# Decoder layer on one core: the grid's keys and values move out of the batch loop into a stage of their own

**Trace summary.** How to read it: one execution, slowest core, us unless ns; L and a number is a source line. 1 busy time by engine, 2 the same in 40 slices (tenths; PEclk the granted TensorE clock), 3 DMA queues, 4 the chain that set the end, 5 groups by cost and what they waited for, 6 DMA issues and landing times. The chain is left out here.

```text
span 2920.4 us, 66037 instructions
## 1 busy us (share of the span) xinstructions
PE 2639.5 (90%) x18368; PEld 2034.7 (70%) x18368; DVE 1658.7 (57%) x6379; ACT 1787.8 (61%) x4892; POOL 1658.8 (57%) x1641
## 2 busy tenths in 40 slices
PE   3999999999999999999999999999999999959930
PEld 2777777777777777777777777777777777649920
DVE  2455555655555565656555655555565656545546
ACT  2666666666666666666666666666666666636623
POOL 1556666666666666666666666666666666510057
PEclk8999999999999999999999999999999999969965
DMA  6011001110101110011001100101110010023246
GB/s 218 24 31 34 25 26 33 33 33 29 32 25 32 33 32 30 29 31 32 23 24 31 31 31 27 30 24 31 31 31 30 26 30 18 12 112 130 94 140 220
DMA packets 67917, 137.91 MB, mean 47 GB/s; under 512 B 9031, under 2 KB 17618, under 8 KB 65440
## 3 DMA queue, kind: packets, MB, share of 16 engines
q1 hardware_dynamic: 61728, 125.00, 13.2%
q0 software_dynamic: 6144, 12.37, 1.4%
HBM read 108.20 MB, written 33.55 MB: 49 GB/s over the span
## 5 line engine op out<-in xcount | busy, mean ns | idle before, releaser
L998 POOL TENSOR_SCALAR prob<-prob,inv_total 128x333 f32<-128x333 f32 x512 | 593.3, 1159 | 727.6 <-DVE inv_total L751 727.2
L745 DVE CUSTOM_DVE_ANT_0 masked<-score,mask_add 128x333 f32<-128x333 f32 x1024 | 475.9, 502 | 512.8 <-PE score L425 497.9
L628 ACT ACTIVATE prob<-masked,low 128x333 f32<-128x333 f32 x1024 | 576.4, 565 | 252.7 <-DVE low L745 252.7
L635 ACT ACTIVATE prob_t<-prt 128x384 f32<-128x384 f32 x1024 | 474.5, 490 | 96.9 <-PE prt L453 78.2
L453 PE MATMUL prt<-consts,prob 128*128 128x128 f32 x3072 | 475.9, 278 | 1.6 <-POOL prob L998 1.6
L453 PEld LDWEIGHTS prt<-consts,prob 128*128 128x128 f32 x3072 | 345.3, 145 | 101.4 <-issue 77.2
L467 PE MATMUL score<-prob_t,v_s 128*64 128x256 f32 (+1 forms) x3072 | 388.8, 388 | 0.7 <-ACT prob_t L635 0.7
L425 PE MATMUL score<-k_s,q_s 64*128 64x333 f32 x2048 | 356.1, 466 | 0.0
L761 DVE TENSOR_TENSOR o_t_lo<-score,o_t_hi 128x256 fp32r<-128x256 f32 x256 | 107.7, 421 | 379.2 <-ACT o_t_hi L641 379.2
L467 PEld LDWEIGHTS score<-prob_t,v_s 128*64 128x64 f32 (+1 forms) x3072 | 198.2, 136 | 156.1 <-issue 73.0
L963 POOL TENSOR_SCALAR mask_add<-mask_in 128x1024 bf16<-128x1024 uint8 x256 | 272.5, 1064 | 21.6
(11 more groups left out here) (173 smaller groups left out, 6131.4 us busy)
## 6 DMA issues: line engine op xcount, KB each, us to landing
mask_in<-in_mask SPq DMA_DIRECT2D x128, 256.0 KB, 2.8
f_t_in<-in_f_t SPq DMA_DIRECT2D x32, 333.0 KB, 2.9
x_t_in<-in_x_t SPq DMA_DIRECT2D x32, 256.0 KB, 2.9
x_in<-in_x SPq DMA_DIRECT2D x32, 256.0 KB, 3.0
x_dram<-x SPq DMA_DIRECT2D x32, 256.0 KB, 2.1
wi_in<-in_wi SPq DMA_DIRECT2D x8, 1024.0 KB, 6.1
wo_in<-in_wo_e SPq DMA_DIRECT2D x8, 1024.0 KB, 8.4
base<-x_dram SPq DMA_DIRECT2D x32, 256.0 KB, 3.5
```

The source lines that it names most:

```text
L628: act.activation(prob[:, m, 0:NK], masked[:, m, :], ACT.Exp, bias=low[:, c:c + 1], scale=-1.0, accum_out=total[:, c:c + 1]).then_inc(prob_ ...
L635: act.activation(prob_t[:, i, :, t * P:t * P + P], prt[m % 2][:, 0:PW].rearrange("p (k q) -> p k q", k=3), ACT.Copy).then_inc(prob_t_ready, 1)
L745: dve.tensor_tensor_reduce(masked[:, m, :], score[m][:, 0:NK], mask_add[:, c % (4 * RING), :], -SCALE, 3e38, ALU.add, ALU.min, low[:, c:c ...
L998: pool.tensor_scalar(prob[:, m, 0:NK], prob[:, m, 0:NK], inv_total[:, c:c + 1], None, ALU.mult).then_inc(pool_weighted, 1)
```

**Starting point.**

| what | value |
|---|---|
| median of 3 runs | 2920.88 us (2919.8 to 2923.02) |
| profiled execution, its time and its span | 2922.24 us, 2920.4 us |
| busy share of the span: TensorE, VectorE, ScalarE, GpSimd | 90%, 57%, 61%, 57% |
| stretch from 1000 to 1080 us, busy: TensorE, VectorE, ScalarE, GpSimd | 77.57, 47.38, 51.59, 49.00 us |
| granted TensorE clock in that stretch | 1.00 |
| instructions of the grid's values on TensorE (`wgv`) | 256, four for each half of a batch |
| instructions of the grid's keys on TensorE (`wgk`) | 1024, four for each pair of heads of a batch |

**Reference program.**

```python
k  = keys @ Wk.T + bk             # 256 side tokens
gk = key_grid @ Wgk.T + bgk       # 77 grid tokens
k_new = concatenate([k, gk], axis=1)
v  = values @ Wv.T + bv
gv = key_grid @ Wgv.T + bgv
v_new = concatenate([v, gv], axis=1)
q = queries @ Wq.T + bq
att = einsum('bhqd,bhdk->bhqk', q, k_new) * scale
att[..., :nk] = where(attention_mask, -inf, att[..., :nk])
att = softmax(att)
out = einsum('bhqk,bhkd->bhqd', att, v_new)
return out @ Wo.T + bo
```

**Modification.** A stage `prepare` runs ahead of the batch loop. It loads and splits all weights, and computes the grid's keys and values of all batches, 6 batches (462 tokens) at a time, as three fp32r products; the results go to DRAM. In the loop, transfers put them into `k_s` and `v_s`. The biases of the side tokens' keys and values are folded away: a bias on all keys cancels in the softmax, so grid keys get `bgk - bk`; grid values get `bgv - bv`, and `bv` times the output weights is added to `bo`. With that GpSimd's additions of the value biases go as well.

```diff
+GROUP = 6 * G
+GROUPS = [(c, min(GROUP, B * G - c)) for c in range(0, B * G, GROUP)]
+def prepare(nc, io, consts, weights, gk_dram, gv_dram):
...
+            def products(out, lhs, rhs):
+                for k in range(KC):
+                    for i, (x, y) in enumerate(((0, 0), (0, 1), (1, 0))):
+                        mm = pe.matmul(out, lhs[x][:, k], rhs[y][:, k], start=(k == 0 and i == 0),
+                                       stop=(k == KC - 1 and i == 2))
+                return mm
...
+            for g in range(len(GROUPS)):
+                pe.wait_ge(ctx_split, g + 1)
+                if g == 0:
+                    pe.wait_ge(stage_split, KC)
+                for j in range(PAIRS):
+                    keys(PAIRS * g + j, g, j)
+                    if g == 0 and j == 0:
+                        pe.wait_ge(stage_split, first)
+                    if done < len(tiles) and tiles[done][0] == g:
+                        _, t, rows, _, i = tiles[done]
+                        values(done, g, t, rows, i)
+                        done += 1
+            pe.wait_ge(stage_split, len(stages))
...
+            for j in range(PAIRS):
+                for i, w in enumerate(weights.wo):
+                    mm = pe.matmul(gv_ps[0][:, 0:C], bv_rows[:, j, :], w[:, j, :].bitcast(F32), start=(j == 0 and i == 0),
+                                   stop=(j == PAIRS - 1 and i == 1))
...
+            def load_grid_keys(b, j):
+                wait(sp, score_full, STEPS * b + 4 * (j - RING) + 4)
+                stand(sp, sp_stood)
+                sp.dma_start(k_s[:, j % RING, S:NK], gk_dram[j][:, bass.ds(b * G, G)]).then_inc(gk_loaded[j % RING], 16)
+            def load_grid_values(b, i):
+                wait(sp, out_full, PAIRS * b - (0 if i else PAIRS // 2))
+                stand(sp, sp_stood)
+                cols = slice(i * 512, i * 512 + 512)
+                sp.dma_start(v_s[0:G, 2, cols], gv_dram[bass.ds(b * G, G), cols]).then_inc(gv_loaded[i], 16)
...
 def scores(p, j):
+                pe.wait_ge(gk_loaded[j % RING], 16 * (PAIRS // RING * p + j // RING + 1))
...
 def keys(b, j):
-                multiply(proj[:, 0:S], part(wk, f), f_t, KC)
-                multiply(proj[:, S:NK], wgk[:, :, f], g_t, KC).then_inc(k_full, 1)
+                multiply(proj[:, 0:S], part(wk, f), f_t, KC).then_inc(k_full, 1)
...
 def values(b, n, ps):
-                if t < 2:
-                    mm = multiply(ps[:, :], part(f_t, slice(t * P, t * P + P)), part(wv, cols), KC)
-                else:
-                    mm = multiply(ps[0:G, :], g_t, wgv[:, :, cols], KC)
-                mm.then_inc(v_full, 1)
+                multiply(ps[:, :], part(f_t, slice(t * P, t * P + P)), part(wv, cols), KC).then_inc(v_full, 1)
...
 ScalarE's keys(b, j):
-                for n, cols in ((1, slice(0, S)), (2, slice(S, NK))):
-                    last = act.activation(k_s[:, j % RING, cols], proj[:, cols], ACT.Identity,
-                                          bias=col_bias[:, n, j:j + 1])
-                last.then_inc(k_ready, 1)
+                act.activation(k_s[:, j % RING, 0:S], proj[:, 0:S], ACT.Copy).then_inc(k_ready, 1)
...
 GpSimd:
-            def values(b, n):
-                pool.tensor_tensor(v_s[0:rows, t, cols], v_s[0:rows, t, cols], v_bias[0:rows, t // 2, cols],
-                                   ALU.add).then_inc(values_ready, 1)
```

More of the change, by code:

```diff
@@ L10 @@
 from contextlib import ExitStack
+from dataclasses import dataclass
 import concourse.bass as bass
@@ L50 @@
 RING = 2
+OUTS = 4
+GROUP = 6 * G
+GROUPS = [(c, min(GROUP, B * G - c)) for c in range(0, B * G, GROUP)]
 CHAIN = 10
 ROUTER_CHAIN = 17
+@dataclass
+class Weights:
+    wqkv: object
+    wproj: object
+    wq: object
+    wk: object
+    wv: object
+    wo: object
+    wgate: object
+    col_bias: object
+    row_bias: object
+    gk_out: object
+    gv_out: object
+    gk_stored: list
+    gv_stored: list
 def step(s):
@@ L102, in decoder_kernel, with sb, split, sems @@
         half_pow = keep.enter_context(nc.sbuf_tensor("half_pow", [P, TT], F32))
-        attention_and_router(nc, io, consts, weight, gather_at, half_pow, x2_dram, slots_dram)
+        gk_dram = dram("gk_dram", [PAIRS, P, B * G])
+        gv_dram = dram("gv_dram", [B * G, XF])
+        with ExitStack() as w:
+            def sb(name, shape, dt=F32):
+                return w.enter_context(nc.sbuf_tensor(name, shape, dt))
+            def split(name, shape):
+                return sb(name + "_hi", shape, F32R), sb(name + "_lo", shape, F32R)
+            def sems(name):
+                return [w.enter_context(nc.semaphore(f"{name}{i}")) for i in range(OUTS)]
+            weights = Weights(
+                wqkv=split("wqkv", [P, KC, 3 * C]), wproj=sb("wproj", [P, KC, C]), wq=split("wq", [P, KC, XF]),
+                wk=split("wk", [P, KC, XF]), wv=split("wv", [P, KC, XF]), wo=split("wo", [P, PAIRS, C]),
+                wgate=sb("wgate", [P, KC, E]), col_bias=sb("col_bias", [P, 3, PAIRS]),
+                row_bias=sb("row_bias", [P, 4, C]), gk_out=sb("gk_out", [P, OUTS, GROUP]),
+                gv_out=sb("gv_out", [P, OUTS, 512]), gk_stored=sems("gk_stored"), gv_stored=sems("gv_stored"))
+            prepare(nc, io, consts, weights, gk_dram, gv_dram)
+            attention_and_router(nc, io, consts, weights, weight, gather_at, half_pow, x2_dram, slots_dram, gk_dram,
+                                 gv_dram)
@@ L104, in decoder_kernel, with sb, split, sem @@
         experts(nc, io, consts, slots_dram, rows_dram)
         combine(nc, io, weight, gather_at, half_pow, x2_dram, rows_dram)
-def attention_and_router(nc, io, consts, weight, gather_at, half_pow, x2_dram, slots_dram):
+def prepare(nc, io, consts, weights, gk_dram, gv_dram):
+    with ExitStack() as ctx:
+        def sb(name, shape, dt=F32):
+            return ctx.enter_context(nc.sbuf_tensor(name, shape, dt))
+        def split(name, shape):
+            return sb(name + "_hi", shape, F32R), sb(name + "_lo", shape, F32R)
+        def sem(name):
+            return ctx.enter_context(nc.semaphore(name))
+        STAGES = 4
+        wgk = split("wgk", [P, KC, XF])
+        wgv = split("wgv", [P, KC, XF])
+        stage = sb("stage", [P, STAGES, XF])
+        ctx_in = sb("ctx_in", [P, 2, KC, GROUP])
+        ctx_t = [split(f"ctx_t{i}", [P, KC, GROUP]) for i in range(2)]
+        v_bias = sb("v_bias", [P, 2, XF])
+        gv_bias = sb("gv_bias", [P, XF])
+        gk_bias = sb("gk_bias", [P, PAIRS])
+        bv_rows = sb("bv_rows", [P, PAIRS, P])
+        gk_ps = [ctx.enter_context(nc.psum_tensor(f"gk_ps{i}", [P, 512], F32)) for i in range(OUTS)]
+        gv_ps = [ctx.enter_context(nc.psum_tensor(f"gv_ps{i}", [P, 512], F32)) for i in range(OUTS)]
+        staged = [sem(f"staged{i}") for i in range(STAGES)]
+        stage_rounded, stage_split = sem("stage_rounded"), sem("stage_split")
+        ctx_loaded = [sem(f"ctx_loaded{i}") for i in range(2)]
+        ctx_rounded, ctx_split = sem("ctx_rounded"), sem("ctx_split")
+        biases_loaded, weights_loaded, biases_ready = sem("biases_loaded"), sem("weights_loaded"), sem("biases_ready")
+        gk_full, gk_ready, gv_full, gv_ready = sem("gk_full"), sem("gk_ready"), sem("gv_full"), sem("gv_ready")
+        bv_full, bv_ready = sem("bv_full"), sem("bv_ready")
+        bo_full, bo_ready, p_stood = sem("bo_full"), sem("bo_ready"), sem("p_stood")
+        block = ctx.enter_context(nc.Block())
+        stages = []
+        for w, name in ((wgk, "wgk"), (wgv, "wgv"), (weights.wqkv, "wqkv"), (weights.wv, "wv"), (weights.wk, "wk"),
+                        (weights.wq, "wq")):
+            stages += [(io[name][:, k, :], [h[:, k, :] for h in w]) for k in range(KC)]
+        stages += [(io["wo"][:, k * 4:k * 4 + 4, :].rearrange("p j c -> p (j c)"),
+                    [h[:, k * 4:k * 4 + 4, :].rearrange("p j c -> p (j c)") for h in weights.wo]) for k in range(KC)]
+        first = 2 * KC
+        whole = ((weights.wproj, "wproj"), (weights.wgate, "wgate"), (weights.row_bias, "row_bias"))
+        n_gk, n_gv = grid_tiles()
+        def value_tiles():
+            return [(g, t, rows, c0 + t, i) for g, (c0, size) in enumerate(GROUPS) for t, rows in token_tiles(size)
+                    for i in range(2)]
+        def piece_after(n):
+            return first + n // 4 if n % 4 == 3 and first + n // 4 < len(stages) else None
+        @block.sync
+        def _(sp):
+            def load_piece(n):
+                wait(sp, stage_split, n - STAGES + 1)
+                src = stages[n][0]
+                sp.dma_start(stage[:, n % STAGES, 0:src.shape[-1]], src).then_inc(staged[n % STAGES], 16)
+            def load_group(g):
+                c0, size = GROUPS[g]
+                wait(sp, ctx_split, g - 1)
+                batches = slice(c0 // G, (c0 + size) // G)
+                for k in range(KC):
+                    sp.dma_start(ctx_in[:, g % 2, k, 0:size].rearrange("p (b n) -> p b n", n=G),
```

(196 more changed lines are left out.)

28 lines of the change are left out of this document (4 added, 24 removed).

**Estimate beforehand.** TensorE was taken to bound the batch loop, busy 77.57 of 80 us. From 2920.9 us, 203 came off (218 of products less 15 of waits) and 110 were added for the new stage: 2828 us, range 2800 to 2862.

**Effect.** Slower: a run takes 3.3% more time than it did.

The changed kernel takes 3017.05 us (median of 4; 3015.72 to 3017.66), against 2921.89 us for the kernel before on the same chip: a ratio of 1.0326, 95% interval 1.0308 to 1.0344. It is slower by 3.3%; 2828 us were predicted.

The account below looks back on a forecast made before the run.

Parts of the forecast that it names:

- What leaves TensorE there leaves the path: Batch loop: TensorE is the limit, so products removed from it shorten the run, 6.8 us a batch, 218 us over 32.
- waits in step 0: Step 0 of the batch loop: some of the 218 us comes back as waits; 15 us taken off, leaving 203.
- transfers of grid keys are hidden: Batch loop: transfers of grid keys are issued over a step ahead and should be hidden; no time was added for them.
- step 0 shrink from 8.68 to 6.5 us: Batch loop: step 0 loses 2.2 of 8.68 us; ScalarE's own work is close to the 6.5 left, so transposes may wait.
- The new stage: Ahead of the batch loop: the loop's first product starts at about 149 us instead of 39.17, 110 us later.
- three terms that led to that start: Before the loop: about 15 us loading and splitting, 118 of gapless products, 16 for folded biases, stage end and first batch load.
- The strongest way to a slower end: Stage at half pace, 240 us instead of 118, and loop gives back only 109 us: about 3044 us; slower had chance 0.06.

Follow-up runs that it names:

- run 29: Not a follow-up run: the words say that VectorE's loop body is run 29 times, with 28 jumps back; no time belongs to it.

**Why the prediction was wrong.**

**The main cause: the new stage's code moved VectorE's batch loop to a place in the instruction stream from which every jump back has to fetch code again.** The loop's body is run 29 times. At each of the 28 jumps back VectorE stands still for 3.4 us without waiting for anything that the profile shows, and in each period the instruction queue brings five packets more (166 in all against 24, of which two are the new stage's own code by estimate). One of the five arrives within each standstill. With 64 idle VectorE instructions put ahead of the loop, and nothing else altered, the packets fall to 27, the standstill is gone, and the changed kernel takes 2841.2 us instead of 3017.1. The kernel before, whose loop lay well by chance, takes 2969.0 instead of 2921.1 us once its loop is moved by 90 instructions, with 164 packets. So the change without that accident is worth -2.75% (2841.2 us against 2921.1), and with it +3.26%.

**"What leaves TensorE there leaves the path" was the step that failed.** The sum took 218 us of products off the loop, gave 15 us back for waits in step 0, and kept 203. The loop is timed by ScalarE's copy `lin_at`, one in each batch: from the first to the last it took 2409.6 us before and 2394.1 after, and what follows the last one, with the attention of the last batch, became 4.5 us shorter. So the loop gave 20 us, and about 198 came back as standstills and a lower clock where 15 were taken off. With VectorE's loop moved by the 64 idle instructions it took 2222.3 us and the rest 5.6 us less than before: 193 us, 6.1 us in each period, and 25 came back. The step was nearly right, then, as long as VectorE's start of the period was not held up. The profile of before could not show such a standstill, since it had none there; the diff showed that code was put ahead of the loop, but the prediction went through data, transfers and products only, and never asked where the loop's code would come to lie.

**Why 3.4 us cost 6.1.** The changed kernel's steady period, from one batch to the next, is 78.35 us, and 72.21 with the loop moved. Not all of the 3.4 us is added: VectorE waits at this place for the scores in any case, 1.25 us in the changed kernel with the loop moved and 1.65 us in the kernel before. So the jump adds about 2.2 us in the changed kernel and 1.7 us in the kernel before. There the period grows by just that: 79.95 us with its loop moved by 90 instructions, against 78.27. In the changed kernel it grows by 6.1, some 4 us more than was added. What differs is step 0: in the kernel before, TensorE has 1.81 us of grid values to compute while ScalarE and GpSimd catch up. The change had taken them out: TensorE stood still 1.56 and then 2.10 us, and then its granted clock fell to the 1.2 GHz level for some 6 us. Eight products whose result is not used, put in their place, brought the period down to 76.77 us; with no standstill they made it longer, 73.77 against 72.21. So the cost of the standstill with them is 3.0 us instead of 6.1. How much of the difference is the clock and how much the cover was not separated: some 6 us at half the pace are about 3 us of products, by estimate, and the clock still fell behind some jumps in the run with the eight products.

**The scores' transfers and ScalarE in step 0.** The forecast that transfers of grid keys are hidden held: in the changed kernel's page the scores have 0.0 us of idle time ahead of them. The forecast had step 0 shrink from 8.68 to 6.5 us, with transposes perhaps waiting for ScalarE's copies, 15 us in all. With the loop moved, the step taken from the trace was 6.88 us, and its transposes waited 0.24 us for GpSimd and not for ScalarE.

**The new stage** was put at 110 us by the start of the loop's first product and measured 113 (39.17 to 152.6 us). The three terms that led to that start were 15 us of loading, 118 of products and 16 behind them; the trace has about 11.5, 124 and 17. A 462-column product took 0.21 us from start to start where 0.22 was estimated, a 512-column one 0.23 where 0.24 was; but for the first 10 us they came at 0.39 to 0.43, with one wait of 2.44 us.

**With the place of the loop corrected, the sum is close:** 2828 us forecast, 2841 measured; of the missing 13 us, 10 are the loop (193 instead of 203) and 3 the stage.

**The strongest way to a slower end, as it was given,** was a new stage at half pace and a loop that gives back half, 3044 us. The time came out near it, for another reason: the stage kept close to its forecast, and the loop alone lost. A slower end had a chance of 0.06; that was too low for a change that adds much code ahead of a long loop.

**What to carry to other kernels.**

When a change adds or removes instructions ahead of a loop, look at the packets of the instruction queue and at "issue" waits of the first instruction of the loop body, before and after; if packets grow by a whole number for each jump, move the loop by some idle instructions and time again before judging the change. Where a chain of engines may be held up at one place, work for TensorE at just that place can be worth more than its own time, and taking it out can cost more than it saves. A busy share near 1 in a slice does not say that TensorE keeps its pace; read the granted clock and the distance from start to start.

**What the runs showed of the hardware that was not expected.**

- The same 307 instructions of VectorE's loop ran with no refetch when the loop began at 468 or 629 and with five 8 KB packets at each jump when it began at 557, 566 or 693. By remainder of 128 the good places are 84 and 117, the bad ones 45, 53 and 54. Where between these places the border lies was not measured, and what makes a place good is not shown. Counted from the program's first instruction, the loops with a refetch lie over three pieces of 128 instructions (557 to 863, 566 to 872, 693 to 999) and those without over four (468 to 774, 629 to 935). So a buffer of four pieces that must hold the loop and the piece behind it does not explain them by this count; it would if 44 to 73 more instructions stood ahead of the program than are counted, which no run here shows.
- The standstill at the jump was 3.4 us on average in all four kernels that had it, and each of the 28 in each kernel had exactly one packet in it; the other four packets of a period came later. In the changed kernel, with and without the eight extra products, but not in that with a shift of 128, short waits of 0.2 and 0.4 us a period stood beside them.
- More TensorE work shortened the run by 43 us (3017 to 2974) in one kernel and lengthened it by 49 us (2841 to 2890) in its twin whose loop was moved.
